# ScalarE takes the absolute value of h, VectorE keeps one maximum operation a unit, and GpSimd's DMA scratch is halved

## What was changed

ScalarE writes |h| of every "b" unit into one of two halves of a new buffer `ha` (128 x 1024 f32), one unit later, ahead of the unit's store and of the next silu. VectorE does one maximum with that buffer, after the eviction or multiply of the next unit; before, it did two operations with a drain between them. The maximum of the last unit stands after the first step of the products with w2. ScalarE's write waits for the maximum of two units before. The scratch for GpSimd's DMA descriptors is set to 8192 bytes, half of what it was.

```diff
-    nc = bass.Bass("TRN2", target_bir_lowering=False)
+    nc = bass.Bass("TRN2", target_bir_lowering=False, dynamic_dma_scratch_size=8192)
...
+    ha = SB("ha", (128, 2 * HB))
...
+    hab = lambda k: ha[:, (k % 2) * HB:(k % 2 + 1) * HB]
...
+        def running_max(k):
+            kind, hb, t = UB[k]
+            mx = ps[4 + t // 4]
+            v.wait_ge(s_ab, k + 1)
+            v.drain()
+            if hb == W3FIRST and t % 4 == 0:
+                v.tensor_copy(mx[:], hab(k)).then_inc(s_hm, 1)
+            else:
+                v.tensor_tensor(mx[:], mx[:], hab(k), ALU.max).then_inc(s_hm, 1)
...
                 v.tensor_tensor(gs(g), bank(u)[:], gs(g), ALU.mult).then_inc(s_eb, 1)
-                v.drain()
-                mx = ps[4 + t // 4]
-                if hb == W3FIRST and t % 4 == 0:
-                    v.scalar_tensor_tensor(mx[:], gs(g), -1.0, gs(g), ALU.mult, ALU.max
-                                           ).then_inc(s_hm, 1)
-                else:
-                    v.scalar_tensor_tensor(mx[:], gs(g), -1.0, mx[:], ALU.mult, ALU.max)
-                    v.drain()
-                    v.tensor_tensor(mx[:], mx[:], gs(g), ALU.max).then_inc(s_hm, 1)
+            if UNITS[u - 1][0] == "b" and u >= 1:
+                running_max(BORD[UNITS[u - 1]])
+            if kind == "b":
...
             s_first(q)
+            if q == 0:
+                running_max(NT * NHB - 1)
             s_one(q)
...
+        def abs_h(k):
+            sc.wait_ge(s_eb, k + 1)
+            if k >= 2:
+                sc.wait_ge(s_hm, k - 1)
+            sc.activation(hab(k), gs(gslot_b(k)), AF.Abs).then_inc(s_ab, 1)
...
         def store_h(k):
...
-            sc.wait_ge(s_eb, k + 1)
...
+            if u >= 1 and UNITS[u - 1][0] == "b":
+                abs_h(BORD[UNITS[u - 1]])
+                store_h(BORD[UNITS[u - 1]])
             if kind == "a":
...
-            if kind == "b" and BORD[UNITS[u]] >= 1:
-                store_h(BORD[UNITS[u]] - 1)
...
+        abs_h(NT * NHB - 1)
         store_h(NT * NHB - 1)
```

More of the change, by code:

```diff
@@ L493, in build_core_program @@
     s_eb = SEM("s_eb")
+    s_ab = SEM("s_ab")
     s_hm = SEM("s_hm")
```

## What the kernel has to compute

```python
def act_quant(x):
    scale = 127.0 / jnp.clip(jnp.max(jnp.abs(x), axis=-1, keepdims=True), EPS)
    return jnp.clip(jnp.round(x * scale), -128.0, 127.0) / scale

def weight_quant(w):
    scale = 1.0 / jnp.clip(jnp.mean(jnp.abs(w)), EPS)
    return jnp.clip(jnp.round(w * scale), -1.0, 1.0) / scale

def bitlinear(x, w):
    return jnp.einsum('bsd,hd->bsh', act_quant(x), weight_quant(w))

xn = _layernorm(x)                                    # (8, 2048, 2048)
s = _L0_attn_ref(xn, ...)                             # D = 96 selective scan, then + residual
h = jax.nn.silu(bitlinear(xn, w1)) * bitlinear(xn, w3)    # hidden 5632
g = _silu(bitlinear(h, w2))                           # act_quant(h): max of |h| over the 5632
return x + s * g
```

## Baseline

| | |
|---|---|
| Time, median of 3 | 2047.85 us (2047.13 to 2074.73) |
| Time of the profiled execution | 2061.58 us |
| Its span, slowest core (core 3) | 2060.0 us |
| Spans of the 8 cores | 2042.9 to 2060.0 us |
| TensorE busy | 1952.2 us (95%) |
| VectorE busy | 1455.1 us (71%) |
| ScalarE busy | 993.8 us (48%) |
| GpSimd busy | 469.1 us (23%) |
| DMA | 543.26 MB, mean 264 GB/s |

### Its profile

One profiled execution on the slowest core, in us unless ns is written; L12 is line 12 of the kernel. 1 busy time (PEld: TensorE's weight loads), 2 busy tenths in 40 slices (PEclk: granted clock), 3 DMA queues, 4 the chain that ended last, 5 costly groups with the idle time before them and its releaser, 6 DMA issues.

```text
span 2060.0 us, 28291 instructions; the slowest of 8 cores (2042.9 to 2060.0 us)
## 1 busy us (share of the span) xinstructions
PE 1952.2 (95%) x9358; PEld 943.6 (46%) x9358; DVE 1455.1 (71%) x1673; ACT 993.8 (48%) x988; POOL 469.1 (23%) x445
## 2 busy tenths in 40 slices
PE   2767999899999999899999999998999999999998
PEld 2766444344444444344444444444444444444443
DVE  5998334235999887666674666688988776688775
ACT  3887776573222216566664445552344433344341
POOL 0002001000233333333320776282011111111101
PEclk8898999999999999999999999999999999999999
DMA  9999999995899996999986998984576758867561
GB/s 293 328 337 321 321 319 311 324 305 188 268 293 300 290 292 206 294 287 303 293 306 241 307 335 272 321 270 151 152 248 190 242 194 274 269 197 248 179 220 62
DMA packets 155116, 543.26 MB, mean 264 GB/s; under 512 B 22364, under 2 KB 67420, under 8 KB 118908
## 3 DMA queue, kind: packets, MB, share of 16 engines
q1 hardware_dynamic: 57212, 371.92, 55.4%
q0 software_dynamic: 29152, 85.63, 14.7%
q10 hardware_dynamic: 68608, 83.91, 11.9%
HBM read 445.82 MB, written 95.55 MB: 263 GB/s over the span
## 4 chain that ended last, share of the span: by engine, by line
PE 67%; DMA 11%; DVE 10%; issue 4%; DVEq 4%; ACT 3%; SPq 1%; ACTq 0%; POOLq 0%
PE ps L883 38%; PE ps L951 24%; DMA stg<-w2B 5%; DMA stg<-w1B 3%; PE ps L1015 2%; DMA a_scr<-at 2%; DVEq L1316 1%; DVE ps L1322 1%; DVE at L1367 1%; DVE at L1315 1%; DVE at L1145 1%; ACT stg L1452 1%; ACT at L1574 1%; DVE at L1038 1%; DVE stg L1176 1%
## 5 line engine op out<-in xcount | busy, mean ns | idle before, releaser
L883 PE MATMUL ps<-qx,wq 128*128 128x512 bf16 x5632 | 1225.7, 380 | 16.6 <-DVE wq L1145 6.2
L883 PEld LDWEIGHTS ps<-qx,wq 128*128 128x128 fp8e4 x5632 | 551.2, 98 | 689.9 <-issue 35.4
L1456 ACT ACTIVATE stg<-stg,th 128x2048 int16<-128x2048 f32 x132 | 261.9, 1996 | 171.0 <-DMA stg<-w2B 41.3
L1574 ACT ACTIVATE at<-at,th 128x512 f32<-128x512 f32 x176 | 126.4, 719 | 303.4 <-DVE at L1300 298.4
L1315 DVE TENSOR_TENSOR at<-ps,at 128x512 f32<-128x512 f32 x176 | 120.8, 687 | 192.8 <-ACT at L1574 138.3
L1452 ACT ACTIVATE stg<-stg 128x2048 f32<-128x2048 f32 x117 | 223.2, 1912 | 54.8 <-DMA stg<-w2B 24.6
L951 PE MATMUL ps<-at,qx 128*128 128x512 fp8e4 x1056 | 235.8, 379 | 0.4 <-ACT at L1646 0.4
L1176 DVE TENSOR_TENSOR stg<-stg,ev 128x1536 int16<-128x1536 f32 (+1 forms) x120 | 190.2, 1621 | 41.0 <-DMA stg<-h_scr 40.3
L1300 DVE TENSOR_TENSOR at<-ps,at 128x512 f32<-128x512 f32 x128 | 87.7, 687 | 175.6 <-DMA a_scr<-at 89.8
L951 PEld LDWEIGHTS ps<-at,qx 128*128 128x128 f16 x1056 | 103.2, 98 | 130.6 <-issue 9.6
L1145 DVE TENSOR_SCALAR wq<-stg 128x2048 fp8e4<-128x2048 int16 x88 | 129.6, 1472 | 16.3 <-ACT stg L1456 16.3
(11 more groups left out here) (172 smaller groups left out, 1953.7 us busy)
## 6 DMA issues: line engine op xcount, KB each, us to landing
stg<-w2B SPq DMA_DIRECT2D x88, 1024.0 KB, 11.7
stg<-w1B SPq DMA_DIRECT2D x84, 1024.0 KB, 13.2
stg<-w3B SPq DMA_DIRECT2D x81, 1024.0 KB, 12.1
stg<-h_scr SPq DMA_DIRECT2D x60, 768.0 KB, 6.3
h_scr<-at ACTq DMA_DIRECT2D x176, 256.0 KB, 10.0
stg<-h_scr SPq DMA_DIRECT2D x60, 640.0 KB, 6.3
at<-bc_scr POOLq DMA_DIRECT2D x64, 384.0 KB, 8.6
a_scr<-at ACTq DMA_DIRECT2D x72, 256.0 KB, 20.2
```

Source lines behind the costliest of these rows:

```text
L883: return pe.matmul(bank(u)[:], wq_s((m, hb))[:, j:j + 128], qx[:, o:o + 512], start=(c == 0), stop=(c == NCC - 1))
L1456: sc.activation(stgi(p), stg_s(p), AF.Copy, scale=wscale(PIECES[p][1])).then_inc(s_pc, 1)
L1574: sc.activation(gs(g), gs(g), AF.Silu, scale=winv("1")).then_inc(s_ea, 1)
```

## On the chip

New time over old: 0.9936, so faster.

The changed kernel takes 2033.24 us (median of 19 runs), the kernel before 2047.99 us (median of its 19 on the same chips). The ratio is 0.9936, with a 95% interval of 0.9925 to 0.9946. From 2047.85 us that is 13.1 us less (11.1 to 15.4). The medians are over all 19 runs, while the ratio leaves out those in which the cores of a die ran at a lower clock throughout. The profiled execution was a longer one again: 2047.67 us, with a span of 2046.1 us on core 0.

What follows compares the result with a forecast made beforehand. The prediction took TensorE to bound the kernel where the change acts. Of at most 12.5 us of its gaps, a third, about 4 us, would go: 2047.9 - 4 gives 2044 us, between 2034 and 2055.

Steps and rivals of the forecast that it cites:

- TensorE bounds the kernel, and VectorE and ScalarE have room in the stretch of "b" units: From 490 to 780 us TensorE is busy 288.6 of 290 us; VectorE is busy 255.5 and ScalarE 77, neither becoming the bound.
- at most 12.5 us of gaps lay on the path: TensorE's gaps: 1.4 us in the "b" stretch, 9.0 up to 1440 us, some 2 between 1440 and 1480 us.
- The late evictions: In the 660 us after 780 us, TensorE's matmuls waited 9.0 us in all, nearly all for VectorE's evictions.
- a third of the gaps would go: Of TensorE's gaps of at most 12.5 us, the change removes about 4 us, and 0 after 1530 us.
- VectorE would fall to some 200 us in the "b" stretch and ScalarE rise to 134: Of 290 us, VectorE falls from 255.5 us busy, losing 0.70 us a unit; ScalarE rises from 77, gaining one pass.
- the scratch for GpSimd's DMA might cost 3 us for each of the 16 rounds with w2: GpSimd's queue waits for room, so x arrives late, giving about 2092 us; chance of slower by over 2%: 0.04.

## Review

### Why the prediction was right in direction and too small in size

The forecast was 2044 us, about 4 us faster, within 2034 to 2055 us. Measured were 2033.24 us, and a ratio of 0.9936 (0.9925 to 0.9946), 13 us. The direction held, the size was a third of the measured one, and the time lies at the range's lower end, the median just below it.

**The main cause.** The gain comes from the last hidden block, where VectorE was the bound. There it also prepares the first w2 products. TensorE waited 5.1 us for its row scales, ran at the lower clock behind that wait, which cost 2.6 us, and waited 2.1 us more at the first w2 products, about 10 us in all. From the matmuls that spread the first row scales to the first matmuls with `outproj` ("the handover") the eight cores took 87.3 to 89.0 us before and 77.3 us after. With the change in the last block's 16 units alone the ratio was 0.9934, the whole gain; with it in the other 160 alone it was 0.999 (0.9972 to 1.0008). With the matmuls that waited put two units later and VectorE left as it was, the ratio was 0.9986 (0.9959 to 1.0013), and the wait came back as 6.0 us ahead of a w2 product.

**That TensorE bounds the kernel, and VectorE and ScalarE have room in the stretch of "b" units: right.** With the changed form in all units but the last 16, nothing was gained that can be measured, though it took about 0.7 us a unit from VectorE. In that stretch (490 to 780 us) TensorE was busy 283 to 290 of 290 us on the eight cores before and 289 to 290 after.

**That at most 12.5 us of gaps lay on the path: the step that failed.** The sum had 1.4 us in the "b" stretch, 9.0 us up to 1440 us and some 2 us behind it. The 9.0 us were the waits of the unit matmuls only. The matmuls that spread the row scales have a line of their own, and their wait of 5.1 us was not in it. It did show in a row that was at hand: from 1400 to 1440 us TensorE was busy 34.6 of 40 us, at a granted clock of 0.94. Nor had the sum a term for the clock. On core 1 the clock was 0.66 in the 10 us from 1410 us, and the eight matmuls and five units behind the wait took 2.6 us more than after. The late evictions, which made up most of the sum, turned out to be worth between nothing and a few us: with the changed form in all units but the last 16, TensorE's waits for evictions ahead of the handover were 0 to 2.1 us by core instead of 0 to 12.9, at a ratio of 0.999 (0.9972 to 1.0008), and the handover alone had become 1.9 us shorter.

**That a third of the gaps would go: mis-sized.** It was a guess. In the handover 10.2 us of 87.5 went on core 1, and the one wait left there was 0.2 us. The guess looked at the operation removed and missed the place: VectorE had a hole of 0.92 us ahead of each multiply, and the maximum one unit later stands in it. The later place alone, with both old operations, gave a ratio of 0.9943 (0.9915 to 0.9971); one of the two operations left out in the old place, so that the maximum is over h and not |h|, gave 0.9941 (0.9919 to 0.9963). Each was nearly enough.

**That VectorE would fall to some 200 us in the "b" stretch and ScalarE rise to 134: half right.** ScalarE came to 127.6 us, as its pass takes 0.62 and not 0.72 us. VectorE fell only to 217 us; its 16-bit weight clips had become longer, which the last section shows.

**That the scratch for GpSimd's DMA might cost 3 us for each of the 16 rounds with w2: it did not happen.** The 3 us were a guess that came from no row. With the change in the last block alone and the scratch halved, the time behind the handover was 570.2 to 571.5 us, against 569.8 to 571.0 us on seven of the eight cores before. In the profiled execution of after it was 10 to 15 us longer on cores 0, 3 and 7, and TensorE waited 6.8 to 10.6 us there for ScalarE's copies. The copies stand behind casts of h, and these were late because VectorE waited for the loads of h, on SyncE's queue: 52.9 to 64.2 us in total on the three cores, 29.9 to 47.7 us on the five others. What delayed the loads in this execution stays open; the run with the last block alone, with the same scratch, does not show it.

Some 3 of the 13 us are not in the handover (10.2 us). With the change in the last 16 units alone the ratio was as good (0.9934), which speaks against late evictions in the earlier units. The interval (11.1 to 15.4 us) almost reaches the 10.2 us, and where the 3 us come from stays open.

### What to carry to other kernels

Ask of each stage which engine is behind, not which is busiest over the span: VectorE was 71% busy and still set the pace for 80 us. An engine that is behind shows a small, regular idle time at a wait that should have been over, here 0.92 us a pair; putting work that does not depend on that wait into it was worth as much as taking an operation away. And when TensorE's gaps are added up, take the idle time and the clock of each stretch, not the waits of the largest group of matmuls.

### What the runs showed of the hardware

**The clock fell behind some of TensorE's waits and not behind others.** Core 1 of before, stretches with TensorE's granted clock in the third column from the end:

```profile
1360.00:1400.00 40.00, 40.00 (x195) 19.14 (x194) 34.19 (x46) 10.28 (x10) 14.92 (x10) 1.00 0.47 154
1400.00:1440.00 40.00, 34.61 (x154) 16.32 (x153) 33.94 (x45) 12.50 (x13) 0.00 (x0) 0.91 0.51 155
1440.00:1480.00 40.00, 37.93 (x178) 18.40 (x177) 35.99 (x47) 18.00 (x19) 2.16 (x4) 1.00 0.64 185
```

TensorE had been busy throughout, stood for 5.05 us, and the eight matmuls behind took 2.05 instead of 1.05 us, about what the lower of its two levels (1.2 against 2.4 GHz) gives. The granted clock was 0.50 from 1415 to 1420 us and 0.95 in the next us, so the fall lasted some 5 us. Behind the 2.07 us wait of the third row the clock stayed at 1.00. Yet among the products with w2 it fell on the same core behind a wait of about that length: it was 0.54 from 1768 to 1771 us, and 22 matmuls took 6.59 us instead of 4.91:

```profile
1768.19 6.59 PE L951 MATMUL ps<-at,qx 128*128 128x512 fp8e4 x22 [2.28 <-ACT at L1646]
```

So the length of the wait alone does not tell. The Trainium skill (TensorE: Matmul & The Clock Gate, Part 1: The HAM clock gate) says that the array falls to half its clock once it has been idle and rises again with activity; the trace agrees. Here it made the wait of 5.05 us cost about 7.7.

**VectorE's weight clips took longer beside GpSimd once VectorE had less to do.** In the "b" stretch (490 to 780 us) VectorE's 16-bit weight clip took 1600 ns in the mean before (28 of them, 44.8 us, core 3) and 2117 ns after (core 3 again, waits in the columns as above):

```profile
L1148 DVE TENSOR_SCALAR wq<-stg 128x2048 fp8e4<-128x2048 int16 x27 | 57.2, 2117 | 0.7 <-ACT stg L1465 0.7
```

The timeline shows a long one beside GpSimd's multiply:

```profile
567.54 2.36 POOL L696 TENSOR_TENSOR ev<-ev,at 96x1024 f32<-96x1024 f32 x1
567.61 3.38 DVE L1148 TENSOR_SCALAR wq<-stg 128x2048 fp8e4<-128x2048 int16 x1
```

Where GpSimd does not work, the same clip takes 1.22 us. GpSimd's operation ends at 569.90, and VectorE's, begun just behind it, 1.09 us later, as if it had run only then. The Trainium skill (SBUF — State Buffer, SBUF: two separate sides) says that VectorE, in some of its modes, and GpSimd take turns on a shared pair of ports, and that the one that comes second stands still meanwhile; these rows agree. So on core 3 about 12 us of what the change saved VectorE in this stretch went back into the clips (57.2 - 44.8). On core 0, whose VectorE came to the 217 us, the clips took 51.3 us, 6.5 us more than on core 3 before, one reason why it was not 200. By core the mean clip took 1600 to 1695 ns before and 1831 to 2117 after; with the changed form in the last 16 units alone, which lie outside the stretch, it took 1620 to 1739 ns, and with it in all the others 1817 to 2040. It cost the kernel nothing, as TensorE was busy throughout.
